# Row maxima of two heads in one instruction, and one ring of three two-bank buffers for maxima and scores

## The diff under test

The two single banks of the maxima and the two pairs of the scores, six banks in all, become one ring of three buffers of two banks. Each step takes four turns in it: first pair of maxima, first pair of scores, second pair of maxima, second pair of scores; a turn waits until the turn three before it has been read. VectorE reduces two heads in one instruction. The second pair of scores moves behind the weighing of the values. The semaphores' counts follow, and two functions that stood twice in the GpSimd part are there once (not shown).

```diff
--- before.py
+++ after.py
@@ -45,6 +45,8 @@
 HH = H // 2
 NJ = INNER // 128
 CHUNK = 512
+RING = 3
+TURNS = 4
 ALPHA = 0.1
 LN_EPS = 1e-5
 MIN_AMAX = 1e-5
@@ -265,8 +267,7 @@
 
 
 
-        scores_ps = ctx.enter_context(nc.psum_tensor("scores_ps", [128, 2, 2, CHUNK], FP32))
-        maxima_ps = ctx.enter_context(nc.psum_tensor("maxima_ps", [128, 2, CHUNK], FP32))
+        ring_ps = ctx.enter_context(nc.psum_tensor("ring_ps", [128, RING, 2, CHUNK], FP32))
         heads_ps = ctx.enter_context(nc.psum_tensor("heads_ps", [128, CHUNK], FP32))
         work_ps = ctx.enter_context(nc.psum_tensor("work_ps", [128, CHUNK], FP32))
         work16_ps = work_ps[:, :].bitcast(BF16)
@@ -510,39 +511,48 @@
                 if i in NAME_AT and live(it, STAGE_OF[NAME_AT[i]]):
                     work(NAME_AT[i], it)
 
-            def score_for_maximum(n, u, m, parity):
+            def ring_free(turn, it):
+
+                for back in range(RING, 3 * TURNS * STEPS, RING):
+                    earlier, at = divmod(turn - back, TURNS * STEPS)
+                    n, j = divmod(at, TURNS)
+                    stage = SCORES if j % 2 else MAXIMA
+                    if live(it + earlier, stage):
+                        b = it + earlier + stage
+                        if j % 2:
+                            pe.wait_ge(probs_ready[n], b * 2 + (j // 2 + 1))
+                        else:
+                            pe.wait_ge(max_taken[n // 2], b * 4 + (2 * (n % 2) + j // 2 + 1))
+                        return
+
+            def score_for_maximum(n, j, it, parity):
 
                 q, t = divmod(n, TILES)
-                if n % (STEPS // 2) == 0 and u == 0:
+                m = it + MAXIMA
+                if n % (STEPS // 2) == 0 and j == 0:
                     half = n // (STEPS // 2)
                     pe.wait_ge(stack_loaded[half], (m + 1) * (STACK_DMAS * 16))
-
-                if u >= 2:
-                    pe.wait_ge(max_taken[n // 2], m * 8 + (4 * (n % 2) + u - 1))
-                elif n > 0:
-                    e = n - 1
-                    pe.wait_ge(max_taken[e // 2], m * 8 + (4 * (e % 2) + u + 3))
-                elif not isinstance(m, int) or m > 0:
-                    pe.wait_ge(max_taken[STEPS // 2 - 1], m * 8 + (u - 1))
-                head = 4 * q + u
-                nc.tensor.matmul(maxima_ps[0:P, u % 2, 0:T], q_stack[parity][0:ROWS, head, tile_cols(t)],
-                                 k_stack[parity][0:ROWS, head // 2, :], start=True, stop=True)\
-                    .then_inc(max_ready[n // 2], 1)
-
-            def scores(n, k, s, parity):
+                turn = TURNS * n + 2 * j
+                ring_free(turn, it)
+                for g in range(2):
+                    head = 4 * q + 2 * j + g
+                    last = nc.tensor.matmul(ring_ps[0:P, turn % RING, g, 0:T], q_stack[parity][0:ROWS, head, tile_cols(t)],
+                                            k_stack[parity][0:ROWS, head // 2, :], start=True, stop=True)
+                last.then_inc(max_ready[n // 2], 1)
+
+            def scores(n, k, it, parity):
 
                 q, t = divmod(n, TILES)
+                s = it + SCORES
                 if n % (STEPS // 2) == 0 and k == 0:
                     pe.wait_ge(shift_loaded[n // (STEPS // 2)], s * 16 + 16)
                 if isinstance(s, int) and s == 0 and n == 0:
                     pe.wait_ge(rows_of_ones, 2)
                     pe.wait_ge(values_open, 2)
-                if n > 0:
-                    pe.wait_ge(probs_ready[n - 1], s * 2 + (k + 1))
-                elif not isinstance(s, int) or s > 0:
-                    pe.wait_ge(probs_ready[STEPS - 1], s * 2 + (k - 1))
+                turn = TURNS * n + 2 * k + 1
+                ring_free(turn, it)
                 for g in range(2):
-                    last = nc.tensor.matmul(scores_ps[0:P, k, g, 0:T], k_stack[parity][:, 2 * q + k, tile_cols(t)],
+                    last = nc.tensor.matmul(ring_ps[0:P, turn % RING, g, 0:T], k_stack[parity][:, 2 * q + k, tile_cols(t)],
                                             q_stack[parity][:, 4 * q + 2 * k + g, :], start=True, stop=True)
                 last.then_inc(scores_ready[n], 1)
 
@@ -564,26 +574,22 @@
                     last.then_inc(heads_done[q], 1)
 
             def iteration(it, parity):
-                s, m = it + SCORES, it + MAXIMA
+                s = it + SCORES
                 for n in range(STEPS):
                     slot(2 * n, it)
                     if live(it, MAXIMA):
-                        score_for_maximum(n, 0, m, 1 - parity)
+                        score_for_maximum(n, 0, it, 1 - parity)
                     if live(it, SCORES):
-                        scores(n, 0, s, parity)
-                    if live(it, MAXIMA):
-                        score_for_maximum(n, 1, m, 1 - parity)
-                    if live(it, SCORES):
-                        scores(n, 1, s, parity)
+                        scores(n, 0, it, parity)
                     slot(2 * n + 1, it)
                     if live(it, MAXIMA):
-                        score_for_maximum(n, 2, m, 1 - parity)
+                        score_for_maximum(n, 1, it, 1 - parity)
                     if n > 0 and live(it, SCORES):
                         weigh_values(n - 1, s, parity)
                     if n == 0 and live(it, OUTPUT):
                         weigh_values(STEPS - 1, it + OUTPUT, 1 - parity)
-                    if live(it, MAXIMA):
-                        score_for_maximum(n, 3, m, 1 - parity)
+                    if live(it, SCORES):
+                        scores(n, 1, it, parity)
 
             run_iterations(pe, iteration)
 
@@ -591,7 +597,7 @@
         def _(act):
             def exps(n, k, s):
                 act.wait_ge(scores_ready[n], s * 2 + (k + 1))
-                nc.scalar.activation(probs[:, n % TILES, 2 * k:2 * k + 2, :], scores_ps[0:P, k, :, 0:T], ACT.Exp,
+                nc.scalar.activation(probs[:, n % TILES, 2 * k:2 * k + 2, :], ring_ps[0:P, (TURNS * n + 2 * k + 1) % RING, :, 0:T], ACT.Exp,
                                      scale=float(D) ** -0.5).then_inc(probs_ready[n], 1)
 
             def copy_heads(q, b):
@@ -707,15 +713,15 @@
                 nc.vector.memset(values[p][:, :, :, D + 1:32], 0.0)
                 nc.vector.memset(values[p][:, :, :, D:D + 1], 1.0).then_inc(values_open, 1)
 
-            def maximum(n, u, m):
+            def maximum(n, j, m):
                 q, t = divmod(n, TILES)
-                if n % (STEPS // 2) == 0 and u == 0 and (not isinstance(m, int) or m > 0):
+                if n % (STEPS // 2) == 0 and j == 0 and (not isinstance(m, int) or m > 0):
 
                     dve.wait_ge(shift_step[n // (STEPS // 2)], m * SHIFT_STEPS)
-                dve.wait_ge(max_ready[n // 2], m * 8 + (4 * (n % 2) + u + 1))
-                head = 4 * q + u
-                nc.vector.tensor_reduce(maxima[:, t, head:head + 1], maxima_ps[0:P, u % 2, 0:T], axis=AX.X, op=ALU.max)\
-                    .then_inc(max_taken[n // 2], 1)
+                dve.wait_ge(max_ready[n // 2], m * 4 + (2 * (n % 2) + j + 1))
+                head = 4 * q + 2 * j
+                nc.vector.tensor_reduce(maxima[:, t, head:head + 2], ring_ps[0:P, (TURNS * n + 2 * j) % RING, :, 0:T],
+                                        axis=AX.X, op=ALU.max).then_inc(max_taken[n // 2], 1)
 
             def scan(direction, d):
 
@@ -861,8 +867,8 @@
                     for u in range(4):
                         if u == 2:
                             slot(2 * n + 1, it)
-                        if live(it, MAXIMA):
-                            maximum(n, u, it + MAXIMA)
+                        if u % 2 == 0 and live(it, MAXIMA):
+                            maximum(n, u // 2, it + MAXIMA)
                         for work, which, stage in extras.get((n, u), ()):
                             if live(it, stage):
                                 work(which, it + stage)
@@ -895,7 +901,7 @@
                 step = lambda k: b * SHIFT_STEPS + k
                 done = shift_step[half]
                 part = lambda i: shift_parts[:, half, :, i, :]
-                wait_alone(pool, max_taken[STEPS // 4 - 1 if half == 0 else STEPS // 2 - 1], b * 8 + 8, passed)
+                wait_alone(pool, max_taken[STEPS // 4 - 1 if half == 0 else STEPS // 2 - 1], b * 4 + 4, passed)
                 if not isinstance(b, int) or b > 0:
                     wait_alone(pool, filled[f"shift{half}"], b, passed)
                 ts(shift_rest[:, :, :], maxima[:, :, HH * half:HH * (half + 1)], -1.0, 0.0, ALU.mult, ALU.add).then_inc(done, 1)
```

More of the change, by code:

```diff
@@ L965, in quantise_heads @@
                 last.then_inc(a_quantised, 1)
[L967 to L974, removed]
             def add_scans(d):
```

## The computation

```python
sim = jnp.einsum('bghnd,bhsd->bghns', q, k) / scale
attn = jax.nn.softmax(sim, axis=-1)
out = jnp.einsum('bghns,bhsd->bghnd', attn, v)
```

## Where the time went without the edit

| | before |
|---|---|
| time, median of 3 (range) | 2015.37 us (2014.81 to 2016.98) |
| profiled execution, time / span | 2010.03 / 2008.2 us |
| PE busy | 1644.1 us (82%) |
| VectorE (DVE) busy | 1558.1 us (78%) |
| ScalarE (ACT) busy | 1383.2 us (69%) |
| GpSimd (POOL) busy | 956.0 us (48%) |

### Its profile

One profiled execution on the slowest core, in us unless ns is written; L12 is line 12 of the kernel. 1 busy time (PEld: TensorE's weight loads), 2 busy tenths in 40 slices (PEclk: granted clock), 3 DMA queues, 4 the chain that ended last, 5 costly groups with the idle time before them and its releaser, 6 DMA issues. The chain is left out here.

```text
span 2008.2 us, 38288 instructions
## 1 busy us (share of the span) xinstructions
PE 1644.1 (82%) x10466; PEld 955.6 (48%) x10466; DVE 1558.1 (78%) x3877; ACT 1383.2 (69%) x2893; POOL 956.0 (48%) x1518
## 2 busy tenths in 40 slices
PE   0588898888889889889988988988966778777876
PEld 0244444444444444444444444444424556555655
DVE  4377888878887877888887888887726888888886
ACT  2257777777777767777777777776656777777774
POOL 2345555655554555555555556455332433333342
PEclk9989999989999998999999999999988999999998
DMA  3242232333233233223333323323101010000101
GB/s 132 73 115 80 77 94 81 86 90 91 74 86 91 77 94 95 75 77 89 86 86 88 93 74 86 91 76 92 49 2 40 24 31 23 25 28 23 29 24 31
DMA packets 115014, 139.57 MB, mean 70 GB/s; under 512 B 8581, under 2 KB 101349, under 8 KB 114466
## 3 DMA queue, kind: packets, MB, share of 16 engines
q1 hardware_dynamic: 114978, 139.15, 24.9%
HBM read 68.81 MB, written 70.31 MB: 69 GB/s over the span
## 5 line engine op out<-in xcount | busy, mean ns | idle before, releaser
L717 DVE TENSOR_REDUCE maxima<-maxima_ps 125x1 f32<-125x375 f32 x1536 | 789.9, 541 | 231.4 <-PE maxima_ps L528 223.8
L594 ACT ACTIVATE probs<-scores_ps 125x750 f32<-125x750 f32 x768 | 590.9, 791 | 82.2 <-PE scores_ps L545 78.9
L528 PE MATMUL maxima_ps<-k_stack,q_stack 96*125 96x375 bf16 x1536 | 561.6, 372 | 39.1 <-DVE maxima L717 31.5
L528 PEld LDWEIGHTS maxima_ps<-k_stack,q_stack 96*125 96x125 bf16 x1536 | 213.8, 142 | 417.4 <-DVE maxima L717 295.5
L545 PE MATMUL scores_ps<-q_stack,k_stack 99*125 99x375 bf16 x1536 | 402.6, 346 | 2.0 <-ACT probs L594 1.8
L561 PE MATMUL heads_ps<-probs,values 125*32 125x375 f32 x3072 | 340.2, 516 | 0.0
L545 PEld LDWEIGHTS scores_ps<-q_stack,k_stack 99*125 99x125 bf16 x1536 | 223.9, 148 | 36.9 <-ACT probs L594 7.0
L1334 POOL TENSOR_SCALAR f_product_ints<-f_product,f_product_small 125x1024 f32<-125x1024 f32 x96 | 107.7, 1122 | 265.3 <-DVE f_product_small L1268 265.3
L1127 PE MATMUL gate_up_ps<-f_gu,f_x_ints_t 128*125 128x512 bf16 x768 | 183.6, 382 | 1.2 <-DVE f_product L1253 0.6
L1147 PE MATMUL down_ps<-f_down,f_product_t 128*125 128x256 bf16 x768 | 102.7, 277 | 58.1 <-DVE f_result L1275 56.9
L1253 DVE SCALAR_TENSOR_TENSOR f_product<-gate_up_ps,f_gate_up_scale,f_silu 125x512 f32<-125x512 f32 x192 | 135.5, 745 | 16.4 <-ACT f_silu L1190 11.6
(11 more groups left out here) (134 smaller groups left out, 2796.2 us busy)
## 6 DMA issues: line engine op xcount, KB each, us to landing
q_stack<-q_scratch SPq DMA_DIRECT2D x64, 562.5 KB, 4.6
q_scratch<-parts SPq DMA_DIRECT2D x64, 281.2 KB, 3.2
k_stack<-k_scratch SPq DMA_DIRECT2D x64, 281.2 KB, 5.2
q_scratch<-parts SPq DMA_DIRECT2D x64, 187.5 KB, 3.8
out<-f_result SPq DMA_DIRECT2D x32, 375.0 KB
k_scratch<-parts SPq DMA_DIRECT2D x32, 281.2 KB, 3.3
x_sb<-x SPq DMA_DIRECT2D x32, 187.5 KB, 4.6
k_scratch<-parts SPq DMA_DIRECT2D x32, 187.5 KB, 3.8
```

Source lines behind the costliest of these rows:

```text
L528: nc.tensor.matmul(maxima_ps[0:P, u % 2, 0:T], q_stack[parity][0:ROWS, head, tile_cols(t)], k_stack[parity][0:ROWS, head // 2, :], start=T ...
L594: nc.scalar.activation(probs[:, n % TILES, 2 * k:2 * k + 2, :], scores_ps[0:P, k, :, 0:T], ACT.Exp, scale=float(D) ** -0.5).then_inc(probs ...
L717: nc.vector.tensor_reduce(maxima[:, t, head:head + 1], maxima_ps[0:P, u % 2, 0:T], axis=AX.X, op=ALU.max)\
```

## Expected

The attention stage bounds the change: no engine full, VectorE and TensorE waiting for each other in turns. About 40% of some 75 us saved on VectorE, 30 us, was to arrive, giving 1,985 us, 8 times in 10 between 1,930 and 2,045.

## Measured

The edit cost 8.5% of the run time.

The changed kernel takes 2187.14 us (median of 4 runs, 2185.17 to 2189.45) against 2016.17 us before in the same comparison: 1.0846 times as long (95% interval 1.0827 to 1.0865), 171 us slower.

The account below looks back on a forecast made before the run.

Parts of the forecast that it names:

- One reduce of 750 elements: VectorE's maxima in the attention stage: about 0.94 us where two of 375 took 1.08, saving 0.05 to 0.14 us a pair.
- some 75: VectorE time saved in us, from a range of 40 to 110 us over 768 pairs of reduces.
- About 40% of what VectorE saves: Share of some 75 us reaching the end, 30 us; the stall behind GpSimd's split of row maxima swallows gains ahead of it.
- A maximum waiting for an exponential, and a score for a maximum, through the shared ring: Added waits in a ring three turns deep; an exponential takes 791 ns, scores keep one and a half pairs of lead, not two.
- the likeliest case, a gain: Whole kernel faster, at 1,985 us: chance 0.55, against same 0.10 and slower 0.35.
- The second pair of a step is issued after the values are weighed: TensorE's order in each attention step: the second pair of scores goes behind the weighing; listed as added, without a size.
- The way to the other side: Coupling passes bursts on ScalarE or VectorE through TensorE's order; 0.1 us in each of roughly 400 steps, about 2,035 us; slower 0.35.
- TensorE's work stays the same: Attention stage: the change removes 768 of 1,536 VectorE reduces and leaves TensorE's work as it was.
- The feed-forward stage: The part from about 1,420 us on, said to have none of the change; the attention stage bounds it.

## Looking back

### Why the prediction was wrong

Forecast were 1,985 us (1,930 to 2,045) and a chance of 0.55 of faster; measured were 2187.14 us, 8.5% slower. The main cause is the place of the second pair of scores. In TensorE's program it moved behind the odd slot, the second maxima and the weighing of the values, and this move alone, made in the kernel before without ring or two-head reduce, gave 2210.29 us against 2017.96 (1.0967 times, 1.0926 to 1.1007): the whole loss and more.

How the move costs time: ScalarE waits for the late scores (its idle time ahead of the exponentials rose from 78.9 to 455.2 us), does its centring and squaring behind the late exponential, and only then copies out the one work bank that all small matmuls share. TensorE, at its next use of that bank, waits: 136 us in the changed kernel, 6.0 before, in a loss of 171. With those centrings and squarings put ahead of the late exponential, and nothing else touched, the changed kernel went from 1.0846 to 1.0464 times the kernel before, and the waits for the bank from 136 to 76.5 us. So this path is shown for a good part of the loss; the rest was not taken apart. With the pair issued ahead of the weighing it took 2092.63 us (1.0369), and with the pair at its old place, ring and two-head reduce kept, 2043.73 us (1.0124).

The Trainium skill, "PSUM — Partial Sum Buffer", section "Engine vs sequencer instructions", says that ScalarE's, VectorE's and GpSimd's queues are strictly first in, first out and that matmuls start and end in program order. The traces agree: a work bank full at 713.72 us (the modelled end of its matmuls) was copied at 715.08, when ScalarE had done the exponential, centring and squaring ahead of it in its program.

Point by point:

- One reduce of 750 elements was to take about 0.94 us where two took 1.08: right. It took 931 ns, and the rows of the reduces fell by 78.9 us (789.9 to 711.0), where I had used some 75. The Trainium skill, "VectorE: DVE Perf Modes", section "The TRN2 errata — SBUF-src ops pay a fixed extra latency per instruction", gives 120 cycles and one per element from PSUM at 0.96 GHz; an estimate from that page is 516 ns for 375 elements and 906 for 750, and the shortest here were 515 and 904 (means 541 and 931).
- About 40% of what VectorE saves was to arrive at the end: too high for this schedule. With 48 of 375 columns left out of each maximum, the kernel before lost 66.7 us of reduces and 15 us at the end (0.9924 times, 0.9905 to 0.9942), 23%. The sign was right and the size about half.
- A maximum waiting for an exponential, and a score for a maximum, through the shared ring: rightly named as a cost, and left out of the sum that gave the forecast. With the pair at its old place and single-head reduces, the ring cost 3.2% (2078.48 us); the two-head instruction gave 1.9% back (2043.73 us), though hardly through shorter waits: the granted clock was 0.941 with it and 0.924 without, and TensorE's busy time 34.6 us shorter. What ties the instruction to the clock is open. So the ring and the two-head reduce together were a loss of 1.2% even without the move, and the likeliest case, a gain, fell here already. In the ring with the old place TensorE waited 65.9 us for maxima, 25.5 before.
- "The second pair of a step is issued after the values are weighed": this is the step that failed. It was listed among what the change adds, and got no price. The way to the other side was priced at 0.1 us in each of some 400 steps and put down to the ring; the move alone cost 192 us over 384 steps, 0.5 us in each. The sum was off too: 40 us on top of the forecast 1,985 are 2,025, not 2,035. The profile before had what was needed to suspect it: ScalarE sat idle for only 78.9 us ahead of 768 exponentials, which means that its scores came in time, and its program has other work for TensorE behind each of them.
- "TensorE's work stays the same": right for the work, 10,466 matmuls in both, and most of what grew is its waiting. But its busy time grew as well, from 1644.1 to 1681.4 us, with the granted clock at 0.930 in place of 0.943; the forecast had no term for that.
- The feed-forward stage was put at about 1,420 us on; the last reduce into the maxima starts at 1456.1. No term of the sum hangs on it.

The parts do not simply add: the move alone costs 9.7%, ring and reduce at the old place 1.2%, both together 8.5%. With the pair in its late place the ring and the two-head reduce thus gave about 1.2% back; why they help there stays open, and so does what the two-head instruction alone is worth with the late place.

### What to carry to other kernels

When an instruction moves in the program of one engine, price it at its consumer: note when the consumer was ready for it before, and go down the consumer's own program to the next thing that somebody else waits for, here a shared bank. An engine at 69% busy need not be slack: ScalarE's work here was in step with its producer, with hardly any idle time ahead of its main instruction, and one pair of matmuls moved later cost half a microsecond per step, in good part through a bank that ScalarE empties for others. A cheaper instruction is worth the share of its time that reaches the end (23% here), and buffers merged to make it possible must cost less than that.

### What the runs showed of the hardware

TensorE's granted clock dropped after a long stall. In the changed kernel, stretches around one wait for GpSimd's split (columns: stretch and its length, busy us and number of instructions of PE, PEld, DVE, ACT and POOL, then the granted clock, DMA share, GB/s):

```profile
724.50:727.70 3.20, 0.00 (x0) 0.00 (x1) 0.67 (x3) 0.55 (x1) 2.21 (x7) 1.00 0.27 90
727.70:731.50 3.80, 3.80 (x18) 1.69 (x19) 2.19 (x3) 2.46 (x8) 0.01 (x1) 0.57 0.33 81
731.50:735.00 3.50, 2.94 (x19) 1.22 (x19) 2.16 (x6) 3.02 (x9) 2.59 (x6) 0.98 0.91 236
```

TensorE stood still for the 3.2 us of the first stretch, and in the 3.8 us after it the granted clock was 0.57, near the lower of its two levels (1.2 of 2.4 GHz); in the next stretch it was back at 0.98. Here the stall cost a second time: in the slow stretch a pair of score matmuls took 0.83 us, where 0.48 is usual. The kernel before has such a stall as well (3.48 us from 704.95 us, after which the weighing of the values took 1.48 us where 0.84 is usual).

The clock has a share in the difference all the same. The mean granted clock of the profiled execution was 0.943 before and 0.930 in the changed kernel. If the clock is always at one of the two levels, that is, as an estimate, 229 of 2008.2 us at the lower one before and 306 of 2184.4 us after; 77 us more at half the speed are up to 38 us of TensorE's time. Its busy time grew by 37.3 us with no matmul more, about a fifth of the loss. Why the clock was low for longer is not shown. In the kernel with only the late place the same estimate, from a clock of 0.936 over 2204.9 us, gives some 27 of the 70.5 us by which TensorE's busy time grew there; the rest of those stays open.
